# A four-layer graph network on one core: one block to the end, roots one group ahead, second values spread over chunks, output stored by chunks

### What does this kernel compute?

```python
h = relu(layernorm(x)); x = x + sage_twice(h)
h = relu(layernorm(x)); x = x + sage_undirected(h)
h = relu(layernorm(x)); x = x + typed_messages(h)
h = relu(layernorm(x))
def _gat_conv(x, W, a_src, a_dst, b, src, dst):       # self loops are added
    h = (x @ W).reshape(n, 4, 32)
    e_src = sum(h * a_src, -1); e_dst = sum(h * a_dst, -1)
    e = leaky_relu(e_src[src] + e_dst[dst], 0.2)
    ex = exp(e - segment_max(e, dst)[dst])
    att = ex / segment_sum(ex, dst)[dst]
    return segment_sum(h[src] * att, dst).reshape(n, 128) + b
x = x + 0.5 * _gat_conv(h, W1, ..., src, dst) + 0.5 * _gat_conv(h, W2, ..., dst, src)
```

### What does the change do?

The layers, the attention and the blocks for other inputs become one block, with the branches in it behind a semaphore `decided`; the blocks for other inputs move behind the attention. In the end of the layers ScalarE takes the root of a group one group earlier. The second way's values are made in 25 places in chunks 2 to 6 (counted from one), where before they took 25 steps in a row from step 5 of chunk 5; for that `VAL` is a ring of 40 tiles and `V` has one buffer. Every finished chunk of the second way is stored on its own.

```diff
+    decided, kept_out = sem("decided"), sem("kept_out")
+    whole = ExitStack()
+    block = whole.enter_context(nc.Block())
...
-        with nc.Block() as block:
             @block.sync
...
                     join(0)
                     join(1)
+                spread(LAYERS, 0, E2)
                     for g in range(QUADS + 3):
-                        if g < QUADS:
-                            spread(LAYERS, g, E2)
                         if g + 2 < QUADS:
                             join(g + 2)
+                    if g + 1 < QUADS:
+                        spread(LAYERS, g + 1, E2)
                         if g < QUADS:
                             normalize(LAYERS, g, E1)
...
+                nc.vector.tensor_scalar(path[:, NOT_MILD:NOT_MILD + 1], within[:, 0:1], -1.0, 1.0, ALU.mult, ALU.add).then_inc(decided, 1)
...
                 square(LAYERS, 0, E1, E2)
                 square(LAYERS, 1, E1, E2)
+            root(LAYERS, 0)
                 for g in range(QUADS + 2):
-                    if g < QUADS:
-                        root(LAYERS, g)
                     if g + 2 < QUADS:
                         square(LAYERS, g + 2, E1, E2)
+                if g + 1 < QUADS:
+                    root(LAYERS, g + 1)
...
-            V = sb(inner_ctx, "V", [P, 2, GROUPS, 2 * SIDE])
-            VAL = [sb(inner_ctx, "VAL0", [P, NT, 2 * SIDE + LADDER], BF16),
+        V = sb(inner_ctx, "V", [P, GROUPS, 2 * SIDE])
+        VAL = [sb(inner_ctx, "VAL0", [P, HELD * GROUPS, 2 * SIDE + LADDER], BF16),
...
+        def held(w, g):
+            r = (w * GROUPS + g) % HELD
+            return slice(r * GROUPS, (r + 1) * GROUPS)
...
-                steps = {}
-                for way, at, groups in ((0, 0, range(1, GROUPS)), (1, (NCHUNK - 1) * NT + GROUPS, range(GROUPS))):
-                    for g in groups:
-                        start = at + (g - (1 - way)) * GROUPS
-                        for phase in range(GROUPS):
-                            steps[start + phase] = (way, g, phase)
+            steps = {g * GROUPS + phase - GROUPS: (0, g, phase) for g in range(1, GROUPS) for phase in range(GROUPS)}
+            second = [(1, g, phase) for g in range(GROUPS) for phase in range(GROUPS)]
+            places = [m * NT + j for m in (1, 2, 3) for j in (1, 3, 17, 20, 23)]
+            places += [4 * NT + j for j in (1, 14, 16, 18, 20, 22, 24)] + [5 * NT + j for j in (1, 3, 5)]
+            steps.update(zip(places, second))
...
+                def store(n):
+                    sp.wait_ge(finished, n + 1)
+                    lo, up = (n - NCHUNK) * GROUPS, (n - NCHUNK + 1) * GROUPS
+                    whole_tiles = min(up, NT - 1)
+                    sp.dma_start(out[lo * P:whole_tiles * P, :].rearrange("(t p) d -> p t d", p=P), X[:, lo:whole_tiles, :]).then_inc(kept_out, 16)
...
+                        if k == STORE_AT and n > NCHUNK:
+                            store(n - 1)
+                store(CHUNKS - 1)
+                sp.wait_ge(kept_out, 16 * (NCHUNK + 1))
...
+                    else:
+                        dve.wait_ge(valued, w * GROUPS + g)
...
-                            if w:
-                                dve.wait_ge(weighed, (NCHUNK - 1) * NT + (g + 1) * GROUPS)
+                    if w * GROUPS + g >= HELD:
+                        dve.wait_ge(weighed, (NCHUNK - 1) * NT + (w * GROUPS + g - HELD + 1) * GROUPS)
...
-                sp.dma_start(out[0:(NT - 1) * P, :].rearrange("(t p) d -> p t d", p=P), X[:, 0:NT - 1, :]).then_inc(done, 16)
-                sp.dma_start(out[(NT - 1) * P:N, :], X[0:N - (NT - 1) * P, NT - 1, :]).then_inc(done, 16)
-                sp.wait_ge(done, 32)
```

More of the change, by code:

```diff
@@ new lines, in _, with program_of @@
+        @block.sync
+        def _(sp):
+            def program_of(sp, m):
+                for i, (l, which, j, k, _) in enumerate(turns(m)):
+                    slot = i % SLOTS
+                    if i >= SLOTS:
+                        sp.wait_ge(used, i - SLOTS + 1)
+                    for half, what in enumerate(which):
+                        to = halves(slot)[:, half, :] if m.fast else AB[:, slot, :]
+                        sp.dma_start(to, adj[m, what][k * P:(k + 1) * P, :]).then_inc(loaded[slot], 16)
+            both(sp, program_of)
+            for i in range(4):
+                sp.wait_ge(rowed, 1 + i)
+                sp.dma_start(rows_dram[i if i < 2 else 4 + i].rearrange("h (t q) -> (h t) q", q=P), rows[0:HEADS * NT, i, :]).then_inc(stored, 16)
+            sp.wait_ge(stored, 64)
@@ L1199, in phase @@
[L1199 to L1208 removed]
+                        if l == NORMED:
+                            drained(l, g)
+                            step(nc.vector.tensor_tensor(t2, t1, own(SAGE, g), ALU.add))
+                            step(nc.vector.tensor_tensor(x, x, t2, ALU.add))
@@ L1983, in program @@
-    with ExitStack() as ctx:
-        done = sem("stored")
-        with nc.Block() as block:
-            @block.sync
-            def _(sp):
-                sp.dma_start(out[0:(NT - 1) * P, :].rearrange("(t p) d -> p t d", p=P), X[:, 0:NT - 1, :]).then_inc(done, 16)
-                sp.dma_start(out[(NT - 1) * P:N, :], X[0:N - (NT - 1) * P, NT - 1, :]).then_inc(done, 16)
-                sp.wait_ge(done, 32)
+                    if l == RELU:
+                        for w, way in enumerate(WAYS):
+                            for i, scorer in enumerate(way["a"]):
+                                step(nc.vector.tensor_tensor(WV[:, :], w_of[way["w"]], b_of[scorer], ALU.mult))
+                                ins = nc.vector.reduce_sum(WA[:, w, i, :], WV[:, :].rearrange("p (h c) -> p h c", c=CH), axis=AX.X)
+                                if w and i:
+                                    ins.then_inc(weighted, 1)
+                                else:
+                                    step(ins)
@@ new lines, in program_of, with join @@
+                dve.wait_ge(passed, LAYERS)
+                for g in range(QUADS):
+                    nc.vector.scalar_tensor_tensor(out=quad(E2, g), in0=bank_of(g).rearrange("p (t d) -> p t d", d=D), scalar=SC[:, TYPED, 1:2], in1=own(TYPED, g),
+                                                   op0=ALU.mult, op1=ALU.add).then_inc(summed, 1)
+                nc.vector.memset(GE[:, :, :, :, CH:CH1], 1.0)
+                def join(g):
+                    dve.wait_ge(rectified, g + 1)
+                    step(nc.vector.tensor_tensor(quad(X, g), quad(X, g), quad(E1, g), ALU.add))
+                    centre(g, E1)
@@ new lines, in scores @@
+                def scores(u):
+                    tiles, banks = rounds_of(u)
+                    dve.wait_ge(featured, u + 1)
+                    nc.vector.tensor_copy(ES[:, :, :, :, tiles[0]:tiles[-1] + 1].rearrange("p w i h t -> p t (w i h)"), PA[:, banks, 2 * D:2 * D + 4 * HEADS]).then_inc(scored, 1)
+                join(0)
+                join(1)
+                spread(LAYERS, 0, E2)
+                for g in range(QUADS + 3):
+                    if g + 2 < QUADS:
+                        join(g + 2)
+                    if g + 1 < QUADS:
+                        spread(LAYERS, g + 1, E2)
+                    if g < QUADS:
+                        normalize(LAYERS, g, E1)
+                    for u in (2 * g - 6, 2 * g - 5):
+                        if 0 <= u < ROUNDS:
+                            scores(u)
@@ new lines, in program_of @@
+                dve.wait_ge(scored, ROUNDS)
+                step(nc.vector.tensor_reduce(reach[:, 0:1], ES[:, :, 0, :, :], axis=AX.XYZ, op=ALU.max, apply_absolute_value=True))
+                nc.vector.tensor_scalar(ES2[:, :, :, :], ES[:, :, 0, :, :], SLOPE, None, ALU.mult).then_inc(reached, 1)
+                for i in range(4):
+                    dve.wait_ge(turned, sum(UNITS_OF) + QUADS + i + 1)
+                    nc.vector.tensor_copy(rows[0:HEADS * NT, i, :], PA[0:HEADS * NT, i, 0:P]).then_inc(rowed, 1)
@@ new lines, in _, with drain, square, root @@
+        def _(act):
+            act.wait_ge(measured, 1)
+            def drain(l):
+                act.wait_ge(passed, l)
+                for g in range(BY_VECTOR, QUADS):
+                    for i, t in enumerate(tiles_of(g)):
+                        ins = nc.scalar.activation(T1[:, t, :], PA[:, g, i * D:(i + 1) * D], ACT.Copy, scale=RS[:, l - 1, t:t + 1])
+                    ins.then_inc(drained_a, 1)
+            def square(l, g, t1, t2):
+                act.wait_ge(centred, (l - (l > SAGE)) * QUADS + g + 1)
+                nc.scalar.activation(quad(t2, g), quad(t1, g), ACT.Square).then_inc(squared, 1)
+            def root(l, g):
+                act.wait_ge(vars_, (l - (l > SAGE)) * QUADS + g + 1)
+                nc.scalar.activation(std[:, quad_cols(g)], var[:, quad_cols(g)], ACT.Sqrt, bias=small[:, 0:1], scale=1.0 / D).then_inc(deviation, 1)
+            def phase(l, g, p):
+                if l == SAGE:
+                    if p == 2:
```

(272 more changed lines are left out.)

1406 lines of the change are left out of this document (543 added, 863 removed).

### What did one profiled run look like?

One profiled execution on the slowest core, in us unless ns is written; L12 is line 12 of the kernel. 1 busy time (PEld: TensorE's weight loads), 2 busy tenths in 40 slices (PEclk: granted clock), 3 DMA queues, 4 the chain that ended last, 5 costly groups with the idle time before them and its releaser, 6 DMA issues. The chain is left out here.

```text
span 1669.2 us, 61760 instructions
## 1 busy us (share of the span) xinstructions
PE 1370.9 (82%) x28394; PEld 1294.1 (78%) x28394; DVE 1172.8 (70%) x1661; ACT 913.3 (55%) x1597; POOL 23.9 (1%) x35
## 2 busy tenths in 40 slices
PE   3667777498996775999756899999978999999992
PEld 1566676398995674889735899999978999999992
DVE  7999999333216655650258988879799978779782
ACT  1679788112112112220136687887857687888880
POOL 4100000000000000000000000000000000000000
PEclk9778888599997997999977999999999999999996
DMA  2468778676676993568503132332312132323221
GB/s 84 145 229 267 237 259 274 201 249 223 212 252 253 364 326 113 199 206 294 194 6 112 52 91 60 94 90 63 94 42 83 53 94 62 90 64 89 62 63 42
DMA packets 159640, 249.87 MB, mean 150 GB/s; under 512 B 15160, under 2 KB 130357, under 8 KB 159362
## 3 DMA queue, kind: packets, MB, share of 16 engines
q1 hardware_dynamic: 158946, 244.87, 44.8%
q0 software_dynamic: 416, 0.85, 0.2%
HBM read 182.04 MB, written 63.65 MB: 147 GB/s over the span
## 5 line engine op out<-in xcount | busy, mean ns | idle before, releaser
L1796 PE MATMUL fPN<-VAL,MA 128*128 128x66 bf16 x15000 | 671.6, 196 | 35.1 <-DVE MA L1697 32.9
L1622 ACT ACTIVATE MA<-AROW,UP 128x640 bf16<-128x640 f32 x750 | 563.8, 821 | 152.5 <-PE fPN L1800 147.6
L1796 PEld LDWEIGHTS fPN<-VAL,MA 128*128 128x128 f16 x15000 | 580.1, 99 | 42.2 <-DVE MA L1697 33.9
L1800 PE MATMUL fPN<-VAL,fAC 128*128 128x132 bf16 (+1 forms) x3750 | 440.9, 227 | 1.1 <-issue 1.1
L1333 PEld LDWEIGHTS PA<-HL,AB 128*128 128x128 f16 x6250 | 366.5, 99 | 40.7 <-issue 31.0
L1333 PE MATMUL PA<-HL,AB 128*128 128x128 f16 x6250 | 377.5, 221 | 22.3 <-DVE AB L1091 22.0
L1697 DVE TENSOR_TENSOR MA<-MA,fAC 128x2560 f16<-128x2560 bf16 x250 | 370.9, 1484 | 27.3 <-ACT MA L1622 9.5
L1800 PEld LDWEIGHTS fPN<-VAL,fAC 128*128 128x128 f16 x3750 | 252.9, 99 | 1.2 <-issue 1.2
L620 ACT ACTIVATE SG<-PW 128x400 f16<-128x400 f32 x400 | 169.8, 573 | 34.7 <-PE PW L527 34.7
L1688 DVE TENSOR_SCALAR MA<-AROW,NES 128x640 bf16<-128x640 f32 x250 | 136.9, 548 | 70.5 <-PE fPN L1800 70.1
L394 DVE TENSOR_TENSOR OH<-iota_l,KL 128x2048 f16<-128x2048 f16 x100 | 121.4, 1214 | 6.8 <-PE PW L527 5.5
(11 more groups left out here) (232 smaller groups left out, 816.2 us busy)
## 6 DMA issues: line engine op xcount, KB each, us to landing
AB<-adj_sd_f SPq DMA_DIRECT2D x100, 800.0 KB, 4.6
adj_ds_f<-SDS SPq DMA_DIRECT2D x25, 800.0 KB, 6.9
AB<-adj_ds_f SPq DMA_DIRECT2D x25, 800.0 KB, 8.2
AB<-adj_t_f SPq DMA_DIRECT2D x25, 800.0 KB, 4.4
fAC<-adj_sd_f SPq DMA_DIRECT2D x125, 160.0 KB, 2.2
fAC<-adj_ds_f SPq DMA_DIRECT2D x125, 160.0 KB, 2.2
adj_sd_f<-SG SPq DMA_DIRECT2D x12, 1600.0 KB, 7.5
adj_t_f<-SG SPq DMA_DIRECT2D x12, 1600.0 KB, 13.4
```

The costliest lines, as they stand in the source:

```text
L1622: ins = nc.scalar.activation(MA[:, k % SLOTS, h, :].bitcast(BF16), AROW[:, n % 2, h, :], ACT.Relu, bias=UP[:, w, h, k:k + 1], scale=LIFT)
L1796: nc.tensor.matmul(PN[:, bank, h * 2 * CH1:(h + 1) * 2 * CH1].rearrange("p (i n) -> p i n", i=2), MA[:, slot, h, here], pair, start=False, ...
L1800: ins = nc.tensor.matmul(PN[:, bank, 2 * SIDE:2 * SIDE + wide], AC[:, slot, here], VAL[part][:, at, SIDE:SIDE + wide], start=False, stop=F ...
```

### How long did it take before?

| what | value |
|---|---|
| time, median of 3 runs (lowest to highest) | 1672.73 us (1671.88 to 1673.68) |
| the profiled execution's own time | 1671.01 us |
| its span | 1669.2 us |
| TensorE matmul busy | 1370.9 us (82%) |
| VectorE busy | 1172.8 us (70%) |
| ScalarE busy | 913.3 us (55%) |
| mean granted TensorE clock | 0.922 of full speed |
| idle of TensorE before the matmuls of line 1796 | 35.1 us, 32.9 of it for VectorE's clip, line 1697 |

### Did it help?

The kernel now needs 2.5% less time.

| what | before | after |
|---|---|---|
| median (lowest to highest) | 1673.2 us (1671.9 to 1679.3) | 1631.6 us (1630.6 to 1638.2) |
| ratio to before, 95% interval | | 0.9753 (0.9731 to 0.9775) |
| the profiled execution's own time | 1671.0 us | 1638.2 us |
| its span | 1669.2 us | 1636.3 us |
| idle of TensorE before the 66-column matmuls | 35.1 us | 18.8 us |

What follows compares the result with a forecast made beforehand. TensorE was taken to set the attention's pace, except where VectorE, making values in a row, bounds it. Terms of minus 21, 6, 7 and 3 us sum to 37 us: 1672.7 becomes about 1636 us, between 1628 and 1648.

Steps and rivals of the forecast that it cites:

- The row of values: Attention, 1190 to 1340 us: VectorE making second values in a row costs TensorE 27 us; spreading them gives minus 21 us.
- the 6 us left for stalls: Attention, chunks 5 and 6: value places every second step right behind the final part still leave 6 us of stalls.
- a chunk with 65 us of VectorE work fits in 70: Attention: with the values spread, a chunk costs VectorE 65 of 70 us, which was held to fit.
- The end: After the last write of X: store starts about 1 us later, not 8.4, a fifth the size; minus 7 us despite untaken branches.
- The border from the layers to the attention: Last write of the path to attention's first instruction: 7.3 us pass, about 1 us should stay; minus 6 us.
- 1 us for one branch: Layers-to-attention border: of the 7.3 us there, one branch of about 1 us should stay.
- The roots: End of the layers: VectorE's 9.5 us wait for roots behind ScalarE's copies goes; a third counted, minus 3 us.
- The way to a slower kernel: Attention and end: VectorE lacks reserve, TensorE waits 6 to 8 us in chunks 2 to 6, branches cost; about 1678 us, little weight.

### Why the prediction of 1636 us was right, and which terms were off

The change made the kernel 41.6 us faster by the medians (1673.2 to 1631.6 us, ratio 0.9753) and 37.3 us in the stretches that it touches; the forecast was 37 us. The main cause is where the second way's values are made. With their 25 steps put back in a row, and all else as changed, the kernel took 1657.3 us.

**The row of values, forecast minus 21 us: the mechanism right, the size a little low.** The forecast read that from 1190 to 1340 us VectorE bounded the chunks and TensorE lost 27 us. From first to last matmul the attention went from 746.8 to 722.3 us, minus 24.5, and with the row put back to 746.0. The 27 us have two parts in the trace of before. TensorE was idle for 20.4 us before matmuls that waited for VectorE's clip:

```profile
PE fPN L1796 <- DVE MA L1697: 20.4, 19, 8.3
```

The rest is for the most part the clock: the granted clock was 0.95 and 0.98 of the full 2.4 GHz in the two halves; it first fell during a wait of 8.3 us, so part of the matmuls ran at the 1.2 GHz level. A matmul was busy 39.2 and 38.7 ns on average where the undisturbed 1116 to 1190 us show 37.0, about 6 us over the 3293; the clock itself can account for at most 5 of them (5% and 2% of 75 us each). The Trainium skill, "TensorE: Matmul & The Clock Gate", Part 1, says that an idle array falls to half rate; by that rule, the trace agrees. The off step was the 6 us left for stalls in the denser places of chunks 5 and 6: at 26.7 matmuls a microsecond the 3960 of that stretch leave only 2 us, and TensorE waited 2.6 us there for the clip.

**That a chunk with 65 us of VectorE work fits in 70: true, but not sufficient.** With the same five steps of each of chunks 2 to 4 in a row right behind the final part, TensorE waited 10.0 us for the clip in those chunks instead of 2.9, and the attention took 729.7 us instead of 722.3. What that shows is the effect of the places; the account of it is argued from the waits. The five buffers cover a delay once; the final part of 8 us takes it up, since even the changed kernel has one wait of about 1 us a chunk, and VectorE then needs the following steps to win it back. The places that the change chose, most of them two or three steps apart and away from that part, leave it these steps.

**The end, forecast minus 7 us: the term that was mis-sized, minus 4.3 measured.** The forecast had the store start about 1 us behind X, and it started 0.04 us behind it, but the forecast gave the skipped branches too little. Before, the 8.4 us ahead of the store were skipped branches too: VectorE had two behind the attention, and stood still for 3.5 and 3.0 us behind them, until its block ended at 1660.0 us. Now more branches, those of the blocks from the layers' border among them, lie between the landing of the store and the end, where no work overlaps them: 9 us for six branches on SyncE. Without the code behind them the kernel took 1625.5 us, and the stretch from the last write of X was 5.0 us instead of 13.8. The gain that is there comes from the chunks: with the output stored as a whole, in the same block, that stretch was 19.0 us, against 18.1 before the change.

A page bears on the size. The Trainium skill, "Runtime: NRT & Kernel Launch", Instruction fetch mechanics, says that a taken branch to a target out of the window of prefetched code must first fetch its page. The trace fits that: without the code the instruction queue moved 38 packets instead of 50. The same skill's "Advanced Engine Details and Errata", Control Flow Timing, has about 0.11 us for a compare-and-branch, an estimate of 0.7 us for six; here the measurement, 8.8 us, decides. In the trace the branch itself took 0.05 us, with the load and the test in front of it 0.6 to 0.8 us, and behind the fourth and fifth branch SyncE stood still for 1.6 and 2.5 us. That fetching is what it stood still for no run here shows.

**The border from the layers to the attention, forecast minus 6 us, measured minus 4.8.** I left 1 us for one branch; VectorE stood still for 3.6 us. Most of that, 3.1 us, lies behind a branch which the forecast did not count: the jump over the layers' code for another kind of input. It stood there before too, with 3.2 us behind it, so the change could not take it away. One meeting of all engines put back there cost only 1.5 us, since VectorE would have stood still anyway. By difference most of the gain, 3.3 us, is the skipped blocks moved away, and the smaller part ScalarE's early table load and factors.

**The roots, forecast minus 3 us, measured minus 3.7.** VectorE's 9.5 us of waits for roots were gone. With the old order the stretch was 48.3 us instead of 44.1 (43.2 to 44.5 in five more kernels with the same code there) and the waits were 10.0 us. At most half of a removed wait came out as time. Part of it came back in another place: VectorE waited 10.6 us for ScalarE's copies of the features, where it had waited 5.3:

```profile
DVE ES L1134 <- ACT GE L1246: 5.3, 4, 2.8
```

```profile
DVE ES L1134 <- ACT GE L1247: 10.6, 10, 2.4
```

**The way to a slower kernel did not come about.** It took VectorE to have no reserve in chunks 2 to 6. TensorE waited 7.0 us for the clip in all from 960 to 1400 us, against 23.8 before.

The remaining 4 us between the stretches and the medians stay open: the unchanged part ahead of them took 824 to 830 us in the profiled executions, with no order by kernel. The changed kernel's profiled execution had a mean granted clock of 0.924 and took 1638.2 us, the three others 0.930 to 0.934 and 1630.6 to 1631.9. In which stretch they differ is not shown, since only one was traced.

### What carries over to other kernels?

Side work (here the values) on an engine that almost sets the pace is placed by two tests: the load of each period must be below the bounding engine's, and between two lumps there must be enough plain steps to win back the reserve that the buffers hold. Read from the windows where the busy engine changes, and take the lower granted clock behind the stalls into the sum. Code that an input skips is not free: put it where some engine waits anyway, or before the last transfer has landed, not behind the last wait. That holds for every engine that skips: here VectorE came through its own branches 4.8 us behind the landing, so moving SyncE's alone would have saved about 4 us of the 9, an estimate from the changed kernel's trace.

### What did the runs show of the hardware?

- Six skipped branches on SyncE behind its last wait took 9 us, and without their code 0.3 us were left from the landing of the store to the end. The branches took 0.05 us each, the stops behind two of them 1.6 and 2.5 us.
- The next instruction of VectorE's sequencer came 3.1 us behind the branch that jumps over the layers' other code, in the changed kernel, and 3.2 us before the change.
- A meeting of all engines cost 1.5 us net; VectorE stood still for 3.6 us at the same place without it.
- The issue of a second, small store right behind one of 1536 KB kept the queue for 3.5 us, behind one of 256 KB for 0.4 us.
